# Down product of a transformer block as seven products of blocks

## The edit

The down product becomes seven products of blocks as well. Slots of the inner width are taken in 11 pairs, token tiles in 8 pairs, the width in two halves: h gives the 2x2 blocks that stand still in TensorE (sums of them by GpSimd for each token pair), the down weights the seven operands of 512 columns. The operands of all 11 pairs don't fit, so the pairs go in four sets of 2, 3, 3 and 3. A set's seven operands are loaded, and split by ScalarE and VectorE in one instruction each (2 or 3 pairs x 512 columns); all eight token pairs run with them, and the results are added to the 16 rows of tiles in SBUF (`e_y`, which start as the residual), one corner by VectorE and three by VectorE and then GpSimd. During the last token pair of a set the operands of the next are loaded and split. The four sums of down weights are made by GpSimd in the gate and up stage (`combine`), in place in two `d_val` buffers after their first store, and stored a second time. Half-filled last slots are filled with zeros.

```diff
+            if k == SLOTS - 1:
+                eng.wait_ge(self.sums_made, SLOTS // 2)
             eng.dma_start(self.d["wd"][k], val[:, :]).then_inc(self.stored[s], 16)
...
+    def combine(self, pool, u):
+        a, b = self.val[(u - 1) % 3], self.val[u % 3]
+        b11, b12, b21, b22 = a[:, 0:BANK], a[:, BANK:HID], b[:, 0:BANK], b[:, BANK:HID]
+        base = 3 * ((u - UNITS_IN) // 2)
+        for v in (u - 1, u):
+            pool.wait_ge(self.stored[v % 3], self.store_count(v) - 16)
+        pool.tensor_tensor(out=b11, in0=b12, in1=b11, op=ALU.subtract).then_inc(self.combined, 1)
+        pool.wait_ge(self.combined, base + 1)
+        pool.tensor_tensor(out=b12, in0=b22, in1=b12, op=ALU.subtract).then_inc(self.combined, 1)
+        pool.wait_ge(self.combined, base + 2)
+        pool.tensor_tensor(out=b22, in0=b22, in1=b11, op=ALU.subtract).then_inc(self.combined, 1)
+        pool.wait_ge(self.combined, base + 3)
+        pool.tensor_tensor(out=b21, in0=b21, in1=b22, op=ALU.subtract).then_inc(self.sums_made, 1)
+        pool.wait_ge(self.sums_made, base // 3 + 1 + (u == UNITS - 1))
+        for v in (u - 1, u):
+            pool.dma_start(self.d["wt"][v - UNITS_IN], self.val[v % 3][:, :]).then_inc(self.stored[v % 3], 16)
+    @staticmethod
+    def store_count(u):
+        return 16 * len([v for v in range(u % 3, u + 1, 3)]) + 16 * len([v for v in range(u % 3, u + 1, 3) if v >= UNITS_IN])
     def is_stored(self, eng, u):
-        eng.wait_ge(self.stored[u % 3], 16 * (u // 3 + 1))
+        eng.wait_ge(self.stored[u % 3], self.store_count(u))
...
+SETS = (2, 3, 3, 3)
+MOST = max(SETS)
+TOKEN_PAIRS = NKEY // 2
+FIRST_PAIR = HALVES * SLOTS
+PAIRS = len(SETS) * TOKEN_PAIRS
+ALL = PRODUCTS + 7 * PAIRS
+assert 2 * sum(SETS) == SLOTS
+CYCLE, LAST_CYCLE = ("P5", "P2", "P7", "P1", "P6", "P4", "P3"), ("P5", "P7", "P2", "P4", "P3")
...
+def of_pair(jj):
+    g, tp = (jj - FIRST_PAIR) // TOKEN_PAIRS, (jj - FIRST_PAIR) % TOKEN_PAIRS
+    return g, tp, SETS[g]
+def depth(jj):
+    return of_pair(jj)[2] if jj >= FIRST_PAIR else QUAD
+FIRST_SPLIT = {"B11": 292, "T2": 294, "T1": 296, "B21": 299, "T3": 300, "T4": 301, "B22": 302}
+FIRST_AFTER = {"T1": "P6", "B21": "P7", "T3": "R1", "T4": "R3", "B22": "P4"}
+USED_BY = {"B11": "P1", "B21": "P2", "B22": "P3", "T4": "P4", "T1": "P5", "T2": "P6", "T3": "P7"}
+def splits_at(n):
+    for name, at in FIRST_SPLIT.items():
+        if n == at:
+            return 0, name
+    if n < PRODUCTS + 4 or n - 4 >= ALL:
+        return None
+    name, h, jj = product(n - 4)
+    g, tp, _ = of_pair(jj) if h == HALVES else (0, 0, 0)
+    if h < HALVES or tp < TOKEN_PAIRS - 1 or g == len(SETS) - 1:
+        return None
+    return g + 1, TAKES[name]
...
+        self.hf = [Map(nc, keep["k_at"] + 16384 + 8192 * s).put(f"c_hf{s}", [P, 2 * MOST, 2 * P], F32) for s in range(2)]
...
+            g, tp, pairs = of_pair(jj)
+            if g == 0 and tp % 2 == 0:
+                for p in range(2):
+                    sp.wait_ge(self.h_out[tp // 2 % 2][p], 16 * SLOTS // 2 * (tp // 4 + 1))
+            first = 2 * sum(SETS[:g])
+            src = self.d["hs"][first:first + 2 * pairs].rearrange("n p t -> p n t")[:, :, 2 * P * tp:2 * P * (tp + 1)]
+            sp.dma_start(self.hf[s][:, 0:2 * pairs, :], src).then_inc(self.wf_in[s], 16)
+        elif is_rest(jj):
...
+    def load_third(self, sp, g, name):
+        if g:
+            sp.wait_ge(self.ready, position(USED_BY[name], HALVES, g * TOKEN_PAIRS - 1) + 1)
+        elif name in FIRST_AFTER:
+            after = FIRST_AFTER[name]
+            sp.wait_ge(self.ready, position(after, HALVES - 1, TILES if after[0] == "R" else TILES - 1) + 1)
+        src, half, col = {"B11": ("wd", 0, 0), "B21": ("wd", 1, 0), "B22": ("wd", 1, 1), "T1": ("wt", 0, 0),
+                          "T3": ("wt", 0, 1), "T4": ("wt", 1, 0), "T2": ("wt", 1, 1)}[name]
+        first, pairs = sum(SETS[:g]), SETS[g]
+        tiles = self.d[src].rearrange("(i h) p c -> h p i c", h=2)[half][:, first:first + pairs, bass.ts(col, BANK)]
+        sp.dma_start(self.td[name].bitcast(F32)[:, 1, 0:pairs, :], tiles).then_inc(self.td_in[name], 16)
...
+    def third_hi(self, act, g, name):
+        pairs = SETS[g]
+        act.wait_ge(self.td_in[name], 16 * (g + 1))
+        t = self.td[name]
+        act.activation(t[:, 0, 0:pairs, :], t.bitcast(F32)[:, 1, 0:pairs, :], ACT.Copy).then_inc(self.td_hi_done, 1)
+    def third_lo(self, dve, g, name):
+        pairs, t = SETS[g], self.td[name]
+        order = list(FIRST_SPLIT)
+        dve.wait_ge(self.td_hi_done, 7 * g + order.index(name) + 1)
+        dve.tensor_tensor(out=t[:, 1, 0:pairs, :], in0=t.bitcast(F32)[:, 1, 0:pairs, :],
+                          in1=t.bitcast(F32)[:, 0, 0:pairs, :], op=ALU.subtract).then_inc(self.td_lo_done, 1)
+    def third_split(self, pe, g, name):
+        pe.wait_ge(self.td_lo_done, 7 * g + list(FIRST_SPLIT).index(name) + 1)
...
+    def sync_third(self, sp):
+        out_tiles = self.d["out"].rearrange("(n p) h -> n p h", p=P)
+        def store(t):
+            sp.wait_ge(self.normed, t + 1)
+            sp.dma_start(out_tiles[t], self.y[t][:, :]).then_inc(self.stored, 16)
+        for j in range(PAIRS):
+            g, tp, _ = of_pair(FIRST_PAIR + j)
+            last, after = tp == TOKEN_PAIRS - 1 and g < len(SETS) - 1, tp == 0 and g > 0
+            if after:
+                for name in ("T4", "B22"):
+                    self.load_third(sp, g, name)
+            if last:
+                for name in ("B11", "T2", "T1", "B21"):
+                    self.load_third(sp, g + 1, name)
+            if j + 2 < PAIRS:
+                self.load_weights(sp, FIRST_PAIR + j + 2)
+            if last:
+                self.load_third(sp, g + 1, "T3")
+            if g == 0 and 1 <= tp + 1 < TOKEN_PAIRS and tp + 1 > 1:
+                self.load_sums(sp, tp + 1)
+            if g == len(SETS) - 1 and tp >= 2:
+                for t in (2 * tp - 4, 2 * tp - 3):
+                    store(t)
+        for t in range(NKEY - 4, NKEY):
+            store(t)
+        sp.wait_ge(self.stored, 16 * NKEY)
...
+                if u >= UNITS_IN and u % 2:
+                    self.dq.combine(pool, u)
...
+    def gpsimd_third(self, pool):
+        norm = Steps(pool, self.pool_step, 0)
+        def add(jj, corner):
+            j, (g, tp, _) = jj - FIRST_PAIR, of_pair(jj)
+            s = jj % 2
+            if g == 0:
+                self.y_loaded(pool, tp)
+            if corner == "22":
+                pool.wait_ge(self.c22_done, full(jj))
+                y, e = self.y[2 * tp + 1][:, BANK:HID], self.u3[s]
+            elif corner == "21":
+                pool.wait_ge(self.c21_done, full(jj))
+                y, e = self.y[2 * tp + 1][:, 0:BANK], self.p1s[s]
+            else:
+                pool.wait_ge(self.c12_done, jj + 1)
+                y, e = self.y[2 * tp][:, BANK:HID], self.u2[s]
+            pool.wait_ge(self.y_sum, 3 * j if corner == "22" else 3 * j + 1 + (corner == "12"))
+            pool.tensor_tensor(out=y, in0=y, in1=e[:, :], op=ALU.add).then_inc(self.y_sum, 1)
+        def rstd(t):
+            pool.wait_ge(self.var_done, t + 1)
+            rstd_steps(pool, self.mv[:, t, :], self.var_eps[:, t:t + 1], self.rstd[:, t:t + 1], self.neg_mean[:, t:t + 1],
+                       self.keep["minus_half"][:, 0:1], norm, self.rstd_done)
+        self.sums_first(pool, FIRST_PAIR)
+        self.sums_last(pool, FIRST_PAIR)
+        for j in range(PAIRS):
+            jj = FIRST_PAIR + j
+            g, tp, _ = of_pair(jj)
+            if j + 1 < PAIRS:
+                self.sums_first(pool, jj + 1)
+            if j:
+                add(jj - 1, "21")
+                add(jj - 1, "12")
+            add(jj, "22")
+            if j + 1 < PAIRS:
+                self.sums_last(pool, jj + 1)
+            if g == len(SETS) - 1 and tp:
+                rstd(2 * tp - 2)
+                rstd(2 * tp - 1)
+        add(FIRST_PAIR + PAIRS - 1, "21")
+        add(FIRST_PAIR + PAIRS - 1, "12")
+        rstd(NKEY - 2)
+        rstd(NKEY - 1)
...
+            elif third and name == "P2":
+                g, tp, _ = of_pair(jj)
+                if g == 0:
+                    self.y_loaded(dve, tp)
+                else:
+                    dve.wait_ge(self.y11_done, j3 - TOKEN_PAIRS + 1)
+                y = self.y[2 * tp][:, 0:BANK]
+                dve.tensor_tensor(y, a, y, ALU.add).then_inc(self.y11_done, 1)
+            elif third and name == "P4":
+                dve.tensor_tensor(self.p1s[s][:, :], self.p1s[s][:, :], b, ALU.add).then_inc(self.c21_done, 1)
+            elif third and name == "P3":
+                dve.wait_ge(self.u2_done, full(jj))
+                dve.tensor_tensor(self.u2[s][:, :], self.u2[s][:, :], c, ALU.add).then_inc(self.c12_done, 1)
...
+            if splits_at(n) is not None:
+                self.third_lo(dve, *splits_at(n))
             if makes_block(n + 3):
                 self.block_lo(dve, n + 3)
...
```

(101 more changed lines are left out.)

364 lines of the change are left out of this document (107 added, 257 removed).

## The program it belongs to

```python
x = layernorm(x + attention(x, Wqkv, bqkv, Wo, bo))
Wg, Wu, Wd = dequant(gate), dequant(up), dequant(down)   # (w4 - (z4 + 1)) * scale
h = silu(x @ Wg) * (x @ Wu)        # 2048 x 2752
x = layernorm(x + h @ Wd)          # 2048 x 1024
```

## Where the time went without the edit

| | |
|---|---|
| median of three executions | 1794.57 us |
| the profiled execution | 1790.45 us, span 1788.6 us |
| PE busy | 1731.2 us (97%), 7944 matmuls |
| DVE, ACT, POOL busy | 1094.1, 578.8, 586.0 us |
| chain that ended last | PE 80%, DMA 7%, DVE 5%, POOL 4% |
| HBM read, written | 211.48 MB, 86.32 MB |

### One profiled run, no edit

How to read it: one execution, slowest core, us unless ns; L and a number is a source line. 1 busy time by engine, 2 the same in 40 slices (tenths; PEclk the granted TensorE clock), 3 DMA queues, 4 the chain that set the end, 5 groups by cost and what they waited for, 6 DMA issues and landing times.

```text
span 1788.6 us, 21336 instructions
## 1 busy us (share of the span) xinstructions
PE 1731.2 (97%) x7944; PEld 1428.2 (80%) x7944; DVE 1094.1 (61%) x1480; ACT 578.8 (32%) x942; POOL 586.0 (33%) x597
## 2 busy tenths in 40 slices
PE   8999899978999999999999999999999999999997
PEld 7888677756888888878888888888888888888885
DVE  7566777844877886645677777687553325432332
ACT  4223233322523323323433333333342223323332
POOL 4232534752456563552244435444000000000111
PEclk9999999998999999999999999999999999999999
DMA  6666464674535654444444555554643336435344
GB/s 216 222 205 225 152 224 130 247 273 146 178 128 179 206 170 139 153 178 146 165 159 133 172 178 161 162 189 131 205 149 100 113 117 202 144 111 156 121 149 154
DMA packets 108550, 298.94 MB, mean 167 GB/s; under 512 B 13237, under 2 KB 14481, under 8 KB 102048
## 3 DMA queue, kind: packets, MB, share of 16 engines
q1 hardware_dynamic: 84096, 207.52, 34.3%
q0 software_dynamic: 23920, 86.91, 15.2%
q10 hardware_dynamic: 432, 3.15, 0.5%
HBM read 211.48 MB, written 86.32 MB: 166 GB/s over the span
## 4 chain that ended last, share of the span: by engine, by line
PE 80%; DMA 7%; DVE 5%; POOL 4%; issue 2%; ACT 1%; SPq 0%; ACTq 0%; POOLq 0%; DVEq 0%
PE ps L90 27%; PE ps L91 26%; PE ps L92 26%; DMA d_sz<-table_up,idx_in 1%; PE ps L1104 1%; DMA c_xe<-x_scratch 1%; POOL b_x L648 1%; DVE b_stats L509 1%; DMA d_sz<-table_gate,idx_in 1%; DMA xe_scratch<-b_xe 1%; DMA xe_scratch<-c_xe 1%; DMA b_x<-x 1%; DVE b_neg_max L753 1%; DVE d_val L153 1%; DVE b_pt_lo L734 1%
## 5 line engine op out<-in xcount | busy, mean ns | idle before, releaser
L1465 DVE TENSOR_TENSOR e_h<-e_h 128x512 fp32r<-128x512 f32 (+1 forms) x176 | 121.7, 691 | 274.9 <-ACT e_h L1460 274.9
L90 PE MATMUL ps<-e_w,e_h 128*128 128x512 f32 (+1 forms) x704 | 276.2, 392 | 0.0
L91 PE MATMUL ps<-e_w,e_h 128*128 128x512 f32 (+1 forms) x704 | 273.9, 389 | 0.0
L92 PE MATMUL ps<-e_w,e_h 128*128 128x512 f32 (+1 forms) x704 | 273.9, 389 | 0.0
L90 PE MATMUL ps<-c_T,c_s 128*128 128x512 f32 x680 | 266.0, 391 | 3.7 <-DVE c_s L1060 3.7
L91 PE MATMUL ps<-c_T,c_s 128*128 128x512 f32 x680 | 265.1, 390 | 0.0
L92 PE MATMUL ps<-c_T,c_s 128*128 128x512 f32 x680 | 264.6, 389 | 0.0
L1460 ACT ACTIVATE e_h<-e_h 128x512 fp32r<-128x512 f32 (+1 forms) x176 | 111.1, 631 | 313.3 <-DMA e_h<-hs 307.4
L90 PE MATMUL ps<-c_B,c_s 128*128 128x512 f32 x528 | 207.2, 392 | 0.0
L92 PE MATMUL ps<-c_B,c_s 128*128 128x512 f32 x528 | 206.4, 391 | 0.0
L91 PE MATMUL ps<-c_B,c_s 128*128 128x512 f32 x528 | 206.3, 391 | 0.0
(11 more groups left out here) (159 smaller groups left out, 3085.3 us busy)
## 6 DMA issues: line engine op xcount, KB each, us to landing
c_wf<-w_in SPq DMA_DIRECT2D x42, 1024.0 KB, 6.9
e_h<-hs SPq DMA_DIRECT2D x168, 256.0 KB, 3.2
w_in<-d_val POOLq DMA_DIRECT2D x48, 448.0 KB, 6.5
hs<-c_h SPq DMA_DIRECT2D x84, 256.0 KB, 2.7
wd<-d_val POOLq DMA_DIRECT2D x22, 512.0 KB, 6.4
e_w<-wd SPq DMA_DIRECT2D x42, 256.0 KB, 4.3
a_x_f<-xT SPq DMA_DIRECT2D x32, 256.0 KB, 6.8
b_x<-x SPq DMA_DIRECT2D x16, 512.0 KB, 7.5
```

Source lines behind the costliest of these rows:

```text
L90: pe.matmul(out, lhs[0], rhs[0], start=first, stop=False, skip_group_check=chained)
L91: pe.matmul(out, lhs[0], rhs[1], start=False, stop=False, skip_group_check=chained)
L92: return pe.matmul(out, lhs[1], rhs[0], start=False, stop=last, skip_group_check=chained)
L1465: dve.tensor_tensor(self.h[s][0:rows, 1, :], self.h[s].bitcast(F32)[0:rows, 1, :], self.h[s].bitcast(F32)[0:rows, 0, :], ALU.subtract).the ...
```

## On the chip

The kernel now needs 0.62% more time.

| | before | after |
|---|---|---|
| median (five runs each) | 1792.26 us | 1804.71 us |
| ratio of the times, 95% interval | | 1.0062 (1.0042 to 1.0082) |
| span of the profiled execution | 1788.6 us | 1802.8 us |
| PE busy, matmuls | 1731.2 us, 7944 | 1690.4 us, 7680 |
| DVE, ACT, POOL busy | 1094.1, 578.8, 586.0 us | 1284.6, 599.9, 942.7 us |

What follows compares the result with a forecast made beforehand. The prediction took TensorE to bound the down product, busy for all 495 of 495 us. Its sum was 1794.6 - 60 (matmuls) + 11 (set changes) + 12 (gate and up) + 4 (first set) + 2 (tail) = 1763 us, range 1743 to 1787.

Steps and rivals of the forecast that it cites:

- The gain: Down product, bound by TensorE: 264 matmuls go at 0.229 us each, worth 60 us, all on the path setting the end.
- the term of 12 us for the gate and up stage: Gate and up stage: VectorE stands in the next centring up to 12 us, half hidden; about 12 us over the stage.
- The way to a slower kernel that the prediction named: Buffer waits stop TensorE 6 us in nearly all eleven pairs, each set change costs 10: 1831 us; chance of slower 0.08.
- The changes of set: Down product: reloading and splitting seven operands costs 7 us at the first change, 2 at each other, 11 in all.
- The estimate of 1.75 us for a split: Down product, set changes: VectorE takes an estimated 1.75 us for 1536 elements, seven of these 12.3 us.
- GpSimd in the first set: Down product, first set: 3.2 us of sums and 4.3 us of additions in a 9.6 us cycle, costing 4 us.
- The tail: End of the kernel: wider rows at the end cost 2 us.

## Review

### Why the prediction was wrong

The prediction was 1763 us with a range of 1743 to 1787, and 88% for faster. It was 1804.7 us against 1792.3, slower by 0.6%.

**The main cause.** The sums of down weights that GpSimd makes in the gate and up stage, each behind a store and ahead of another, lengthened that stage by 38.2 us (439.8 to 478.0 us), more than the down product got faster (483.7 to 448.2 us, 35.5 us). With these sums, their wait and the second store left out, the stage took 439.7 us and the kernel 1764.9 us, 40 us less than with them.

**The gain was sized right.** The prediction put 60 us for 264 matmuls at 0.229 us. The trace has exactly as many less, at the same pace where nothing stops them (176 to 178 in 40 us in both kernels).

**The step that failed is the term of 12 us for the gate and up stage.** It measured 38.2. The prediction said that GpSimd must wait for the store of a pair of buffers, make four sums and store again before a buffer is free; that in places VectorE would stand in the centring of the next down weights for up to 12 us; and that half would be hidden. That part was right: VectorE stood 13.14 and 11.99 us at two places, and TensorE stopped for 7.57 and 6.55 us, 14.1 us together. Nor was the chain longer than it was put (6.5 + 6 + 6.5 us): GpSimd stood 6.4 us for each pair on average (70.4 us for 11), its four sums took 6.2 us, the second store 3.8. What failed is that nothing else was in the sum: three things were left out, worth the other 24 us.

- The clock. After each stop of 4.94 us and more TensorE went on with starts 0.43 us apart instead of 0.23, at 1.2 GHz. Counted in missing matmuls, the four stretches of 40 us around the stops lost 38.4 us, of which TensorE stood for only 25.9. The other 12.5 us are what the lower clock cost after the stops, about 3 us a time.
- GpSimd's own work in order. It makes the block sums for TensorE's next products too, and it can't do that while it stands for a store (up to 10.0 us). Just before 1041 us this stopped TensorE for 4.94 us with no buffer wait of VectorE near it: ScalarE stood 11.97 us for a block sum. With the fourth block sum of a column put ahead of the wait, and all the work kept, the kernel took 1797.4 us instead of 1804.7, and the stage 471.1 us: that much of GpSimd's order is worth 7 us of the loss.
- The end of the stage. The kernel makes the first load of the down product wait for all stores, so for the last pair's second store, and VectorE makes the splits in order. The chain of waits after the change has it piece by piece (start, length, what):

```profile
1303.14 3.79 DMA wt<-d_val
1307.07 3.82 DMA e_B<-wd
1310.98 1.07 ACT e_B L1189
```

  TensorE stood 5.20 us behind it, until 1313.9, after a smaller stop of 1.60 us behind a third buffer wait (3.19 us).

The range was too narrow for the same reason: it was built around one engine's wait, and not around a lead that is either kept or used up by all that stands in order. Runs with half of the chain show how sharp that is. With the wait but without the four sums the kernel took 1764.3 us, with the sums but without the first store and its wait 1768.7 (one execution each), with both 1804.7. The way to a slower kernel that the prediction named, a stop of 6 us at nearly all eleven pairs, did not come about; five stops were enough.

**The changes of set** were put at 11 us (7 + 2 + 2). The missing matmuls say 11.7 + 4.6 + 4.4 = 20.7 us, and with the first set's operands kept over all sets, so that nothing is loaded or split at the changes, the down product's matmuls took 430.8 us instead of 448.2. The mechanism was right, the first change being the dear one, the size was not. The prediction weighed VectorE's work against the cycle and gave the load little weight. After the change, the timeline at the first change (idle time in brackets):

```profile
1412.47 1.48 ACT L1189 ACTIVATE e_B<-e_B 128x1536 fp32r<-128x1536 f32 x1 [6.25 <-DMA e_B<-wd]
1413.99 1.76 DVE L1195 TENSOR_TENSOR e_B<-e_B 128x1536 fp32r<-128x1536 f32 x1 [6.21 <-ACT e_B L1189]
...
1416.27 0.80 PE L90 MATMUL ps<-e_B,c_s 128*128 128x512 f32 x1 [5.10 <-DVE c_s L1235]
```

The estimate of 1.75 us for a split holds (1.76). But this load of 0.79 MB, with others just ahead of it and three more behind it, took 9.2 us to land, where the prediction had 6.9 us for 1.0 MB; ScalarE and VectorE stood for it in order, and after the stop of 5.10 us the granted clock was 0.50 once more.

**GpSimd in the first set**, where its sums and additions nearly fill a cycle, was put at 4 us. One stretch of 10 us there lost about 1 us and the others nothing; it kept up. Where GpSimd did cost was the last set, which the sum didn't have: the normalisation joins in, a cycle takes 15.5 us (62.06 us for four) instead of 63 x 0.229 = 14.4, and in most cycles a matmul waits up to 0.9 us for VectorE, which itself stands for GpSimd's addition and then makes 1.5 us of statistics before it empties the bank:

```profile
1720.65 1.28 DVE L542 BATCH_NORM_STATS2 e_stats<-e_y 128x6 f32<-128x512 f32 x2 [1.19 <-POOL e_y L1450]
1721.97 0.21 DVE L545 BATCH_NORM_AGGREGATE e_mv<-e_stats 128x2 f32<-128x12 f32 x1
1722.10 0.64 DVE L1574 TENSOR_TENSOR c_u<-c_p1s,ps 128x512 f32<-128x512 f32 x1
```

That it is this order that makes the cycle longer is read from the trace alone; no run isolated it.

**The tail** was put at 2 us more and took 8.4 more. The last matmul ends at 1784.1 us and VectorE's last addition at 1784.8, but the last two additions of GpSimd stand in its order behind the normalisation of the rows before, and for that it waits until 1786.3 for VectorE's statistics:

```profile
1786.33 0.23 POOL L550 TENSOR_SCALAR e_var_eps<-e_mv 128x1 f32<-128x1 f32 x1 [2.64 <-DVE e_mv L545]
...
1787.71 1.27 POOL L1450 TENSOR_TENSOR e_y<-e_y,c_p1s 128x512 f32<-128x512 f32 x1
1789.12 1.26 POOL L1450 TENSOR_TENSOR e_y<-e_y,c_u 128x512 f32<-128x512 f32 x1
1790.42 1.29 DVE L542 BATCH_NORM_STATS2 e_stats<-e_y 128x6 f32<-128x512 f32 x2 [4.18 <-POOL e_y L1450]
```

The account of the kernel, the down product's parts reckoned at 0.229 us a matmul: -60 for the matmuls, +38 in the gate and up stage, +21 for the changes of set, +4 for the rest of the down product, +8 in the tail, and 3 us by which the two profiled executions differ before any of this, together +14 us between the spans.

### What to carry to other kernels

A product with fewer multiplications pays for operands that must be made, and here they were made in a stage that had no room for them. Before adding a chain of store, work and store to an engine that also feeds TensorE, add up the whole chain from the moment a buffer is filled to the moment it is free, and hold it against the lead, since here half of the chain cost about 2 us and the whole 38. To every stop of TensorE that comes out of this, add what the clock takes after it, here some 3 us for each stop of 5 to 8 us. And in the last stage look at every in-order engine's list for work of earlier tiles that stands ahead of the last one.

### What the runs showed of the hardware

- The lower clock cost about half as much as the stops themselves: 12.5 us beside 25.9 us of standing, with the granted clock at 0.87 to 0.91 over stretches of 40 us, and at 0.50 in the first microseconds after each of the four long stops. In the run with GpSimd's order changed, a stop of 3.70 us was followed by the lower clock too; a stop of 1.60 us wasn't.
- VectorE's splits in the gate and up stage got slower when GpSimd had more to do. From 900 to 1290 us one from `c_sf` took 873 ns on average and one from `c_wf` 1095, against 735 and 875 before; with the sums left out altogether 748 and 873, with the sums but without the first store and its wait 853 and 1096. The Trainium skill, SBUF — State Buffer, Who interferes with whom, says that a VectorE instruction with two inputs in SBUF contends with a GpSimd instruction that reads SBUF; the trace agrees in direction. It isn't the whole of it: with the wait and no sums they still took 827 and 962 ns. And it didn't decide the time: that run with 853 and 1096 ns took 1768.7 us.
- The second store of the same 512 KB landed in 3.8 us (median), the first in 6.9, both from GpSimd's queue in the same stretch. What makes the difference wasn't tried. Where GpSimd stood longest for a first store, 10.04 us until 1028.5, a weight load of 1 MB had been issued at 1016.3 us, between the stores of the pair (1015.4 and 1017.9), and from 1018 to 1028 us the DMA engines were busy at 0.96, with 363 GB/s.
